# Last sums and stores by token tile in two banks, and whole gated units, in the second expert layer

### What is the reference?

```python
def _L1_ffn_ref(x, gw, gb, w1, b1, w3, b3, w2, b2, sw1, sb1, sw3, sb3, sw2, sb2):
    # x: (16, 256, 128) normalised; 32 experts of width 64, 4 of them per token, and a shared one of 128
    weights, indices = _gate(xf, gw, gb)
    cw = jnp.zeros((T, E), xf.dtype).at[jnp.arange(T)[:, None], indices].add(weights)
    def body(y, p):
        w1e, b1e, w3e, b3e, w2e, b2e, we = p
        h = jax.nn.silu(xf @ w1e + b1e) * (xf @ w3e + b3e)
        return (y + we[:, None] * (h @ w2e + b2e), None)
    y, _ = jax.lax.scan(body, y0, (w1, b1, w3, b3, w2, b2, cw.T))
    z = jax.nn.silu(xf @ sw1 + sb1) * (xf @ sw3 + sb3) @ sw2 + sb2
    return (y + z).reshape(shape)
x = x + _L1_ffn_ref(_layernorm(x, axis=-1), ...)
```

### What does the change do?

The diff does four things. The second sequence's `down1` sums go to two banks, bank 7 for the first token tile and bank 1 for the second. In the last unit of each sequence the matmuls are ordered by token tile, and for the second sequence a signal follows the first tile. `last_sum` and the store are done by token tile, four of each instead of two. The first sequence's gated values go to the area of the first layer's second expert weights (dead by then), with room for eight units, so that a gated unit waits for no slot of a ring; and the pieces of TensorE, ScalarE, VectorE and GpSimd are in other orders all through the program. The cut orders of ScalarE and GpSimd, and the middle of the two shown, move pieces in the same way.

```diff
@@ -81,52 +81,52 @@
 TENSOR_ORDER = (
-    "foldw*2 xT0 foldw roped*2 foldw roped*2 values foldo roped scores foldo roped scores foldo roped scores xT0 "
...
-    "max1*2 exp1 out1 max1 exp1 again1 exp1 max1*2 turn4 exp1*2 max1 out1 logits1 exp1 again1 exp1 up1 exp1 out1 "
-    "exp1*3 up1 out1 up1 token1 cw1 up1 attn1 up1 project1 up1*2 down1 up1*2 turn4 up1*2 logits1 up1 down1 up1 "
-    "down1 up1 down1*2 up1*2 down1 up1*2 down1 up1*3 cw1 up1*6 down1 up1*5 down1*5 up1*2 down1*5")
+    "foldw*2 xT0 foldw roped*2 foldw roped*2 foldo*2 values roped scores roped scores foldo roped scores xT0 "
...
+    "project1 max1 exp1 max1 exp1 out1 max1 exp1 again1 exp1 max1*2 turn4 exp1*2 max1 out1 logits1 exp1*2 again1 "
+    "up1 exp1*2 up1 exp1*2 out1 up1 out1 token1 up1 cw1 attn1 up1 project1 up1*2 down1 up1*2 turn4 up1*2 logits1 "
+    "up1*4 down1*3 up1*2 down1*2 up1*3 down1 up1 cw1 up1*8 down1 up1*3 down1*3 up1*2 down1*7")
...
 VECTOR_ORDER = (
...
-    "side0*3 max1 side0 max1*2 side0 max1 side0*3 max1*2 side0*25 up1 side1 side0 side1 up1 side1 up1*2 side1*3 "
-    "up1 side1 up1*2 side1 up1 side1*3 up1 side1*3 weigh1*2 up1*3 side1*5 weigh1 side1 weigh1 side1 up1 side1*3 "
-    "up1 side1 weigh1 side1*4 up1 side1 weigh1 side1 up1 side1 up1 side1 up1 side1*3 up1*2 side1 up1*4 weigh1*2 "
-    "up1*6 weigh1*2 end1 weigh1 up1 weigh1 up1 weigh1*2 up1*2 weigh1*2 end1")
...
+    "side0*3 max1*2 side0*3 side1 side0*20 up1 side0 side1 side0 side1 up1 side0 side1 up1*2 side1*3 up1 side1 "
+    "up1*2 side1 up1 side1*3 up1*2 side1*3 up1*2 weigh1*2 side1*6 weigh1 side1 up1 side1*3 up1 side1*2 weigh1 "
+    "side1 weigh1 side1 up1 side1 up1 side1 weigh1 side1 up1 side1*2 up1 side1*3 up1*2 side1 up1 weigh1 up1*5 "
+    "weigh1 up1*4 weigh1*2 end1 weigh1*2 up1*3 weigh1*2 up1 weigh1*2 end1")
...
@@ -275,10 +275,8 @@
 
         UP1_BANK = [4, 5, 6]
         silu1 = k_area[:, 0:len(UP1_BANK) * S].rearrange("p (q s) -> p q s", s=S)
-        NG1 = 4
-        gated = stage[:, :, :].rearrange("p n c -> p (n c)")[:, 0:2 * NG1 * S]\
-            .rearrange("p (x j s) -> p x j s", x=NG1, j=2)
-        gated_B = probs[:, :].rearrange("p (x j s) -> p x j s", x=UNITS - 1, j=2)
+        gated = [area.rearrange("p (x j s) -> p x j s", x=UNITS - 1, j=2)
+                 for area in (w2_0[:, :, :].rearrange("p c d -> p (c d)"), probs[:, :])]
         h1T = h_area[:, :].rearrange("p (x j s) -> p x j s", x=4, j=2)
         WIDE = 4
         wide_area = [[wqkv0[:, q * WIDE * S:(q + 1) * WIDE * S] for q in range(3)] + [k_more[:, :]],
@@ -296,7 +294,7 @@
         wo0_loaded, w2_0_loaded, w2_1_loaded = signal("wo0_loaded"), signal("w2_0_loaded"), signal("w2_1_loaded")
         w1h_loaded, w1qkv_loaded, w13h_loaded = signal("w1h_loaded"), signal("w1qkv_loaded"), signal("w13h_loaded")
         stage_loaded = [signal(f"stage_loaded{n}") for n in range(2)]
-        y_stored = signal("y_stored")
+        y_stored, tile_done = signal("y_stored"), signal("tile_done")
         rows_stored = [signal(f"rows_stored{s}") for s in range(NS)]
         wide_loaded = [[signal(f"wide_loaded{s}{q}") for q in range(4)] for s in range(NS)]
 
@@ -446,6 +444,10 @@
 
             s, h = divmod(u, NH1)
             return s, h, h // HPG, h % HPG
+
+        def down_out(s, t):
+
+            return (bank[3] if s == 0 else bank[7] if t == 0 else bank[1])[:, t * D:(t + 1) * D]
 
         def unit(x):
 
@@ -528,9 +530,10 @@
                                          cw_rows[s][h, WIDE * q:WIDE * (q + 1), :].partition_broadcast(64))\
                                 .then_inc(wide_loaded[s][q], 16)
                 for s in range(NS):
-                    sp.wait_ge(y_ready, s + 1)
-                    sp.dma_start(out[:, s], xres[:, s]).then_inc(y_stored, 16)
-                sp.wait_ge(y_stored, 16 * NS)
+                    for t in range(T):
+                        sp.wait_ge(y_ready, T * s + t + 1)
+                        sp.dma_start(out[:, s, t], xres[:, s, t]).then_inc(y_stored, 16)
+                sp.wait_ge(y_stored, 16 * NS * T)
 
             @block.tensor
             def _(pe):
@@ -910,15 +913,19 @@
                         pe.wait_ge(hid1_ready, weighed_before(x) + 1)
                     if x == 0:
                         pe.wait_ge(w2_1_loaded, 16)
-                    for j, c in enumerate(chunks):
-                        for t in range(T):
-                            last = n == UNITS - 1 and j == 1 and t == T - 1
-                            mm = pe.matmul(bank[(3, 7)[s]][:, t * D:(t + 1) * D], h1T[:, x % 4, j, t * P:(t + 1) * P],
-                                           w2_1[:, c, :], start=(n == 0 and t == 0), stop=last, skip_group_check=True)
+                    by_chunk = [(j, c, t) for j, c in enumerate(chunks) for t in range(T)]
+                    if n == UNITS - 1:
+                        by_chunk.sort(key=lambda jct: jct[2])
+                    for j, c, t in by_chunk:
+                        last = n == UNITS - 1 and j == 1 and (s == 1 or t == T - 1)
+                        mm = pe.matmul(down_out(s, t), h1T[:, x % 4, j, t * P:(t + 1) * P],
+                                       w2_1[:, c, :], start=(n == 0 and (s == 1 or t == 0)), stop=last, skip_group_check=True)
+                        if s and n == UNITS - 1 and j == 1 and t == 0:
+                            mm.then_inc(tile_done, 1)
                     mm.then_inc(down1_done, 1)
                     if n == 1:
                         for t in range(T):
-                            pe.matmul(bank[(3, 7)[s]][:, t * D:(t + 1) * D], cwT1[:, t * P:(t + 1) * P],
+                            pe.matmul(down_out(s, t), cwT1[:, t * P:(t + 1) * P],
                                       b2_1[:, :], start=False, stop=False, skip_group_check=True)
 
                 pe.wait_ge(zeroed, 1)
@@ -1715,15 +1722,9 @@
                         if x >= 4:
 
                             dve.wait_ge(down1_done, x - 3)
-                    elif s:
-
-                        dve.wait_ge(group_psum, NS * G1)
-                        dst = gated_B[:, n - 1, j, :]
                     else:
-                        dst = gated[:, x % NG1, j, :]
-                        if weighed_before(x) >= NG1:
-
-                            dve.wait_ge(hid1_ready, weighed_before(x) - NG1 + 1)
+                        dve.wait_ge(*((group_psum, NS * G1) if s else (exp_out, NS * E0)))
+                        dst = gated[s][:, n - 1, j, :]
                     dve.scalar_tensor_tensor(out=dst, in0=bank[UP1_BANK[q % 3]][:, S:2 * S], scalar=b13[:, 1, c:c + 1],
                                              in1=silu1[:, q % 3, :], op0=ALU.add, op1=ALU.mult).then_inc(gated_ready, 1)
 
@@ -1735,14 +1736,17 @@
                     if x >= 4:
 
                         dve.wait_ge(down1_done, x - 3)
-                    dve.tensor_tensor(h1T[:, x % 4, :, :], gated_B[:, n - 1, :, :] if s else gated[:, x % NG1, :, :],
+                    dve.tensor_tensor(h1T[:, x % 4, :, :], gated[s][:, n - 1, :, :],
                                       wide_area[s][q][:, c * S:(c + 2) * S].bitcast(F32).rearrange("p (c s) -> p c s", c=2), ALU.mult)\
                         .then_inc(hid1_ready, 1)
 
                 def last_sum(s):
-                    dve.wait_ge(down1_done, UNITS * (s + 1))
-                    dve.tensor_tensor(xres[:, s], by_token(bank[(3, 7)[s]], D), xres[:, s], ALU.add)\
-                        .then_inc(y_ready, 1)
+                    for t in range(T):
+                        if s and t < T - 1:
+                            dve.wait_ge(tile_done, 1)
+                        else:
+                            dve.wait_ge(down1_done, UNITS * (s + 1))
+                        dve.tensor_tensor(xres[:, s, t], down_out(s, t), xres[:, s, t], ALU.add).then_inc(y_ready, 1)
 
                 def way(s):
```

More of the change, by code:

```diff
@@ L83 @@
 TENSOR_ORDER = (
-    "foldw*2 xT0 foldw roped*2 foldw roped*2 values foldo roped scores foldo roped scores foldo roped scores xT0 "
+    "foldw*2 xT0 foldw roped*2 foldw roped*2 foldo*2 values roped scores roped scores foldo roped scores xT0 "
     "turnp foldo roped turnp*2 roped scores turnp roped scores turnp roped outs turnp roped scores turnp*2 values "
-    "scores turnp roped scores turnp roped outs turnp*2 roped scores turnp roped scores turnp*2 roped outs turnp "
-    "roped scores*2 turnp*2 roped turnp outs turnp*2 roped turnp scores*2 project0*2 scores turnp*2 outs turnp*2 "
[10 rows of a table removed]
@@ L99 @@
-SCALAR_ORDER = (
-    "highw*2 ropek highw high highw high values high foldo exps*2 scale exps scale*2 exps foldo scale exps*2 "
-    "scale exps*2 scale*2 exps*2 scale*2 exps values exps scale pair scale*2 exps scale exps*3 pair scale*3 "
-    "exps*3 scale exps pair scale*2 exps scale exps scale*2 exps*2 pair exps scale*2 exps scale exps scale exps "
[4 rows of a table removed]
-VECTOR_ORDER = (
[L109 to L114, removed]
[8 rows of a table removed]
@@ L124 @@
-POOL_ORDER = (
```

(20 more changed lines are left out.)

### What does the profiler show before the change?

One profiled execution on the slowest core, in us unless ns is written; L12 is line 12 of the kernel. 1 busy time (PEld: TensorE's weight loads), 2 busy tenths in 40 slices (PEclk: granted clock), 3 DMA queues, 4 the chain that ended last, 5 costly groups with the idle time before them and its releaser, 6 DMA issues.

```text
span 229.5 us, 5481 instructions; the slowest of 8 cores (228.0 to 229.5 us)
## 1 busy us (share of the span) xinstructions
PE 219.6 (96%) x1878; PEld 195.0 (85%) x1878; DVE 172.8 (75%) x527; ACT 146.5 (64%) x378; POOL 78.4 (34%) x130
## 2 busy tenths in 40 slices
PE   8799999999999989999999999899999898999995
PEld 6688878778887779999999999876787588999995
DVE  4879998998979844664678157991798998998772
ACT  2548999999879971589533646558577835545410
POOL 5659999999968702000010140001110001000000
PEclk9999999999999999999999999999999999999999
DMA  5899970020348697011530120731100009501950
GB/s 114 247 94 302 347 285 0 3 91 0 97 146 275 202 197 168 1 26 74 156 139 0 40 54 0 246 124 49 46 0 4 0 10 232 136 0 43 234 121 23
DMA packets 7272, 24.84 MB, mean 108 GB/s; under 512 B 1813, under 2 KB 3246, under 8 KB 6478
## 3 DMA queue, kind: packets, MB, share of 16 engines
q1 hardware_dynamic: 5950, 15.16, 25.3%
q0 software_dynamic: 1120, 9.24, 13.4%
q10 hardware_dynamic: 176, 0.09, 0.2%
HBM read 23.12 MB, written 0.33 MB: 102 GB/s over the span
## 4 chain that ended last, share of the span: by engine, by line
PE 79%; DVE 13%; DMA 3%; issue 2%; SPq 1%; ACT 1%; DVEq 0%
PE bank L726 13%; PE bank L543 10%; PE bank L538 9%; PE bank L540 8%; PE bank L539 8%; PE bank L916 7%; PE bank L670 7%; PE bank L634 5%; PE bank L788 3%; PE bank L682 3%; DMA probs<-in_lora_w 3%; PE bank L817 2%; PE bank L831 2%; DVE rope_area L1375 1%; DVE probs L1402 1%
## 5 line engine op out<-in xcount | busy, mean ns | idle before, releaser
L1096 ACT ACTIVATE h_area<-bank,b 128x256 f32<-128x256 f32 x64 | 25.8, 474 | 22.1 <-PE bank L540 14.7
L726 PE MATMUL bank<-w,h_area 128*128 128x128 f32 x256 | 32.5, 276 | 0.0
L1055 ACT ACTIVATE probs<-bank,nmax 128x256 f32<-128x256 f32 x64 | 29.4, 471 | 3.3 <-DVE nmax L1426 1.8
L726 PEld LDWEIGHTS bank<-w,h_area 128*128 128x128 f32 x256 | 30.6, 192 | 0.2
L1134 ACT ACTIVATE k_area<-bank,b 128x256 f32<-128x256 f32 x34 | 16.0, 474 | 21.5 <-PE bank L540 21.4
L1184 POOL TENSOR_TENSOR rstd<-var,minus_half 128x2 f32<-128x2 f32 x8 | 5.6, 704 | 69.3 <-DVE var L1344 69.3
L538 PE MATMUL bank<-xT_l,w_h 128*128 128x256 f32 x88 | 26.2, 297 | 0.0
L1062 ACT ACTIVATE probs<-probs,rsums 128x256 f32<-128x256 f32 x56 | 24.8, 507 | 0.7 <-DVE rsums L1437 0.6
L540 PE MATMUL bank<-xT_h,w_h 128*128 128x256 f32 x88 | 24.8, 282 | 0.0
L1113 ACT ACTIVATE probs<-bank 128x512 f32<-128x512 f32 x32 | 18.3, 599 | 7.0 <-PE bank L817 6.3
L1426 DVE TENSOR_REDUCE nmax<-bank 128x2 f32<-128x512 f32 x32 | 21.2, 681 | 0.6 <-PE bank L634 0.4
(11 more groups left out here) (221 smaller groups left out, 572.2 us busy)
## 6 DMA issues: line engine op xcount, KB each, us to landing
w_h<-in_w POOLq DMA_DIRECT2D x1, 2176.0 KB, 11.5
stage<-in_w SPq DMA_DIRECT2D x4, 544.0 KB, 5.0
stage<-in_w SPq DMA_DIRECT2D x4, 512.0 KB, 7.1
w<-in_w SPq DMA_DIRECT2D x1, 2048.0 KB, 20.0
w_0h<-in_w POOLq DMA_DIRECT2D x1, 2048.0 KB, 13.9
w_0l<-in_zeros POOLq DMA_DIRECT2D x1, 2048.0 KB, 10.6
w_0l<-cw_rows SPq DMA_DIRECT2D x8, 256.0 KB, 5.8
wqkv<-in_zeros POOLq DMA_DIRECT2D x1, 1536.0 KB, 10.0
```

Source lines behind the costliest of these rows:

```text
L726: mm = pe.matmul(bank[4 + ee % 2][:, t * D:(t + 1) * D], hT[:, (ee % 2) * 4 + c, t * P:(t + 1) * P], w2_0[:, 4 * (ee % E0) + c, :], start= ...
L1055: act.activation(prob[:, i % 4, t, :], s_bank(i)[:, t * S:(t + 1) * S], ACT.Exp, bias=nmax[:, i % 4, t:t + 1], accum_out=psums[:, i % 4, t ...
L1096: act.activation(hT[:, c % 8, :], bank[n % 2][:, c % 2 * S:(c % 2 + 1) * S], ACT.Gelu, bias=b1_0[:, c % C0:c % C0 + 1]).then_inc(hid0_read ...
```

### How long did it take before?

| | |
|---|---|
| time, median of 3 | 231.24 us (231.18 to 231.29) |
| the profiled execution's own time | 231.52 us |
| its span on the slowest core | 229.5 us (others 228.0 to 229.2 us) |
| granted TensorE clock | 0.999 to 1.000 on all cores |
| TensorE matmuls busy | 219.6 us, 96% of the span |
| VectorE busy | 172.8 us, 75% |
| ScalarE busy | 146.5 us, 64% |
| GpSimd busy | 78.4 us, 34% |

### What was predicted before the run?

TensorE was taken to bound the kernel; 0.3 us at the end plus 0.65 us of idle time made 0.95 us, less 0.15 us for moved waits, so 231.24 falls to 230.4 us, range 229.4 to 231.4 us.

### Faster or slower?

Change in run time: +2.3%.

The kernel after takes 237.1 us (median of 4, 235.68 to 237.46) against 231.23 us: a ratio of 1.0232, 95% interval 1.021 to 1.0255. It is slower by 5.9 us. The prediction was 230.4 us with 231.4 us as its upper end, and faster as the likeliest case.

The account below looks back on a forecast made before the run.

Parts of the forecast that it names:

- faster as the likeliest case: For the whole kernel's time: faster 0.62, the same 0.24, slower 0.14.
- TensorE bounds the kernel and the change leaves its work as it is, so only its idle time and the end can be had: TensorE, busy 219.6 of 229.5 us, keeps its work; only idle time and the part behind its last matmul can be won.
- The end gets 0.3 us shorter by splitting the last sum and store: Behind the last matmul near 226.8 us, a half-width sum and a 64 KB store instead of 128 KB save 0.3 us.
- The 0.65 us wait for the first weighed unit goes: TensorE's idle 0.65 us at 194.4 us, first sequence, goes as three more up-projection chunks, about 2.1 us, come ahead.
- The new orders of the earlier stages cost 0.15 us, and 1.4 us by late scores at the worst: In the attention stages, moved waits that couldn't be added up take 0.15 us off the gain; 1.4 us lost at worst.
- The strongest way to a slower kernel: Early orders, both output folds ahead of the values, delay first scores, softmaxes and later stages: 1.4 us lost, 231.7 us; slower 0.14.

### Why the change made the kernel slower, and which step of the prediction failed

**The main cause.** The change reorders all engines' streams, and in VectorE's it put two subtractions that wait for a DMA (each makes the low half of a 544 KB piece of weights that TensorE uses only from 183 us on) ahead of the first layer's residual sum and routing weights, which TensorE needs next. The second piece can be issued only at about 80 us, when its staging buffer is free, and lands at 92 to 93 us. VectorE stood 7.9 us waiting for the two pieces on the slowest core (it would have idled 5 to 6 us of that anyway, until TensorE's projection was done at 89.7 us), TensorE idled 4.2 us for the routing weights, and ran at half its clock behind that. With these subtractions put back behind that work, and all else of the change kept, the kernel took 229.9 us instead of 237.1 us. With only the two moved ahead in the kernel before, that one took 238.1 us instead of 231.3 us. The cause is thus shown from both sides. As the Trainium skill says in "PSUM — Partial Sum Buffer", section "Engine vs sequencer instructions", the queues of ScalarE, VectorE and GpSimd are strict FIFO; this trace agrees, since the residual sum, whose input was ready at 89.7 us, stood behind the waiting subtraction until 94.1 us.

**The size.** The slowest core's span was 235.0 us; with the subtractions put back the same core took 227.2 us. The same work can be timed in both traces on every core, from TensorE's output projection of the second sequence to that sequence's routing matmul (TensorE's order is the same in both). With the subtractions put back it takes 10.39 us, the same on all eight cores. In the kernel after it takes longer by TensorE's idle time and by what the clock costs:

| core | mean clock | stretch | longer by | of that idle | rest |
|---|---|---|---|---|---|
| 3 | 1.000 | 13.12 us | 2.73 us | 2.57 us | 0.16 us |
| 4 | 0.993 | 16.42 us | 6.03 us | 4.30 us | 1.73 us |
| 2 | 0.985 | 17.44 us | 7.05 us | 4.15 us | 2.90 us |

Core 7, whose clock stayed too, has a rest of 0.2 us, and the other cores at 0.993 have 1.7 to 1.8 us. So the lower clock cost some 1.7 us on five cores and 2.9 us on the slowest. The idle time and the clock's cost add up, and they last: core 2 was 1.0 us late before this stretch (it had waited 1.1 us for a small load early on) and 8.0 us late at 191 us, against 7.8 us at the end. What a kept clock would have won is a different question and stays open. Twelve extra matmuls in TensorE's wait kept the clock at 0.999 or 1.000 on seven of eight cores, but the time was 236.1 us with an interval that takes in the kernel after; one core had 1.1 us in hand near 210 us and lost it again to slower broadcasts of weight rows (7.1 instead of 6.0 us). The Trainium skill, in "TensorE: Matmul & The Clock Gate", section "HAM oscillation — how this bites in real kernels", describes a kernel in which each wait for DMA makes the next matmuls start at half clock. The slowest core's trace agrees: full clock before the idle stretch, 0.50 in the one from 96 to 100 us. On cores 3 and 7, idle for 2.6 and 2.7 us, the clock did not fall.

**Why only some cores.** How long a core waits depends on when its pieces land: the second subtraction began at 89.8 us on one core and at 92.9 us on another. TensorE idled 2.6 us on core 3, which kept its clock at 1.000 and had a span of 229.7 us, and 4.2 us on core 2. The metric takes the slowest core, so a wait that varies between cores costs its worst case. The transfers were saturated: between 76 and 92 us the DMA share of core 2 was 0.97 to 0.99, with the 2176 KB of high halves, a 1536 KB and a 512 KB block of zeros and the two pieces of 544 KB in flight for part or all of it. The Trainium skill says in "DMA: Bandwidth & Descriptors", section "Issuing engines are not separate DMA queues", that transfers from all engines run on the same 16 DMA engines. The trace agrees: the first piece, issued by SyncE, took 13.3 us beside the 2176 KB load that GpSimd issued at 69.5 us, and 3.8 us with that load issued at 62.6 us. With only this load moved to 62.6 us the kernel took 235.6 us instead of 237.1 us: the first piece was on time, but VectorE still waited 7.8 us for the second, which was issued at 79.7 us and took 12.3 us.

**Step by step.**

- *TensorE bounds the kernel and the change leaves its work as it is, so only its idle time and the end can be had.* That held for what can be won. It left out that a new idle stretch can be made (4.2 us), and that TensorE's time for the same work isn't fixed: it was busy 222.4 us after, 219.6 us before, at a mean clock of 0.985.
- *The end gets 0.3 us shorter by splitting the last sum and store.* Right. From the start of the last sum to the end it was 2.7 us before, 2.4 us after and 2.3 us with the split alone. With the split and the new area alone, and the old orders, the kernel's ratio was 0.9993 (0.9982 to 1.0005), so this gain is seen in the trace and not in the times.
- *The 0.65 us wait for the first weighed unit goes.* Right in kind, too large: that wait is gone, and another for weighed units, of 0.26 us, stands at 207 us, so 0.4 us is left. No run took this term alone.
- *The new orders of the earlier stages cost 0.15 us, and 1.4 us by late scores at the worst.* This step failed. An order of hundreds of pieces was booked as a small number without being read. Apart from the two subtractions the new orders are good: the kernel with them put back is 1.2 us faster than the structure with the old orders (229.9 against 231.1 us in the same set of runs), and half of that, 0.6 us at the median core, is there at 183 us, where the second expert layer begins. But the place of two entries in VectorE's order cost 7.2 us: about 4 us of new idle time and 3 us of lower clock on the slowest core, for neither of which the sum had a term. The strongest way to a slower kernel was sought in the first attention stage, which shows no such loss.
- *What the rows of before could have told.* VectorE had the residual sum at 88.44 us, as soon as TensorE's projection released it, and the subtraction first ran at 99.7 us. The first piece was issued at 75.6 us and took 4.5 us, but the second was issued only at 80.7 us, when its staging buffer was free, and took 11.2 us, amid a DMA share of 0.82 to 1.11 between 76 and 88 us: it landed at 91.9 us. Two subtractions moved ahead of the residual sum therefore hold it back from 88.4 us to about 93 us, even if nothing else changes; with only them moved it came at 93.5 us.

### What carries over to other kernels?

When a change replaces an engine's order, look first for pieces that wait for a DMA and have moved forward, and ask when their data land and what stands behind them; an in-order engine makes everything behind pay. Put preparatory work with a distant use behind the work that another engine needs next, and leave slack for the slowest core's transfers, not the mean. A small gain at the end, even if real, says nothing about a reordered stream: cost the stream's moved waits, or give the range a tail for them.

### What did the runs show of the hardware?

An idle stretch on TensorE cost more than its length: on the slowest core 4.2 us idle were followed by 2.9 us lost at 1.2 GHz, with 256-column matmuls at 0.41 us instead of 0.28 us. Cores with the same program and nearly the same wait did not fare alike: core 4 idled 4.3 us, had a mean clock of 0.993 and lost 1.7 us more by it, core 2 idled 4.2 us, had 0.985 and lost 2.9 us. Cores that idled 2.6 and 2.7 us kept the clock, and one that idled 2.9 us had 0.993.

Loads of the same size took very different times beside others: the 544 KB pieces landed 4.5 and 11.2 us after their issue in the kernel before, and 13.3 and 12.5 us after it in the kernel after.
